# Filter layer: the down rows' 74-column blocks are loaded as 64 and 10 columns of weights, in place of 32, 32 and 10

**Profiler page.** The page is one execution under the profiler, slowest core; times in us unless marked ns, Lnnn a source line. Parts: engine busy times, 40 slices in busy tenths (PEclk is TensorE's granted clock), DMA queues, the critical chain, the costliest instruction groups (busy, mean ns, idle before and its releaser), DMA issues.

```text
span 139.9 us, 6138 instructions; the slowest of 8 cores (137.3 to 139.9 us)
## 1 busy us (share of the span) xinstructions
PE 125.4 (90%) x2733; PEld 87.6 (63%) x2733; DVE 96.9 (69%) x226; ACT 72.0 (51%) x156; POOL 40.2 (29%) x50
## 2 busy tenths in 40 slices
PE   5989999898869988999999899998999999999910
PEld 5974758666656984643469666656688677666300
DVE  6478999999225497497497738874776582747862
ACT  4087888977825356432345086758006604497020
POOL 7567997558281000093000000000000000751000
PEclk9999999999975799999999999999999999999995
DMA  4999800000000000000000000000000110416002
GB/s 132 115 313 204 230 19 5 0 5 9 5 5 5 0 0 5 0 5 0 0 5 0 0 5 5 5 7 5 5 0 0 51 33 5 36 9 42 1 0 77
DMA packets 3786, 4.70 MB, mean 34 GB/s; under 512 B 1520, under 2 KB 2736, under 8 KB 3760
## 3 DMA queue, kind: packets, MB, share of 16 engines
q1 hardware_dynamic: 3760, 4.31, 14.8%
HBM read 3.52 MB, written 0.26 MB: 27 GB/s over the span
## 4 chain that ended last, share of the span: by engine, by line
PE 75%; DVE 13%; ACT 6%; issue 4%; DVEq 0%; ACTq 0%
PE pair L1579 14%; PE pair L994 10%; PE pair L172 9%; PE pair L701 5%; PE pair L691 4%; PE pair L1222 4%; PE pair L1200 4%; PE pair L720 3%; PE pair L1191 2%; PE pair L659 2%; ACT X L587 2%; PE pair L1595 2%; PE pair L1253 2%; PE pair L985 2%; PE pair L1028 2%
## 5 line engine op out<-in xcount | busy, mean ns | idle before, releaser
L1357 POOL TENSOR_TENSOR straight<-column,part_cols 128x512 f32<-128x512 f32 x2 | 2.6, 1278 | 56.7 <-DVE column L1419 55.3
L413 POOL TENSOR_TENSOR X<-X,mx 128x1024 f32<-128x1024 f32 (+1 forms) x10 | 15.8, 1577 | 5.4 <-DVE mx L490 5.3
L994 PE MATMUL pair<-xs,w1s 96*32 96x256 f32 (+1 forms) x216 | 15.9, 451 | 0.3 <-DVE xs L881 0.3
L172 PE MATMUL pair<-ident 128*128 128x128 f32 x98 | 13.7, 295 | 0.2 <-DVE x L506 0.2
L172 PEld LDWEIGHTS pair<-ident 128*128 128x128 f32 x98 | 12.5, 205 | 1.3 <-issue 0.8
L1154 ACT ACTIVATE z<-pair,bias 128x138 f32<-128x138 f32 x32 | 9.4, 378 | 7.0 <-PE pair L1200 6.9
L994 PEld LDWEIGHTS pair<-xs,w1s 96*32 96x32 f32 x216 | 6.9, 110 | 9.2 <-issue 5.4
L1579 PE MATMUL pair<-held_yd,w 32*32 32x512 f32 x128 | 11.6, 601 | 0.0
L610 ACT ACTIVATE PT<-pair 128x512 f32<-128x512 f32 x16 | 8.8, 596 | 4.5 <-PE pair L701 4.4
L486 DVE TENSOR_TENSOR X<-pair,table 128x1024 f32<-128x1024 f32 (+1 forms) x10 | 10.0, 1004 | 1.2 <-PE pair L691 1.1
L1579 PE MATMUL pair<-held_xyd,w 32*32 32x512 f32 x160 | 10.6, 602 | 0.0
(11 more groups left out here) (191 smaller groups left out, 288.6 us busy)
## 6 DMA issues: line engine op xcount, KB each, us to landing
w3p<-in_w3p SPq DMA_DIRECT2D x1, 544.0 KB, 6.5
w3m<-in_w3m SPq DMA_DIRECT2D x1, 544.0 KB, 6.9
xw<-in_xw SPq DMA_DIRECT2D x2, 256.0 KB, 3.4
x<-in_x SPq DMA_DIRECT2D x1, 512.0 KB, 6.9
masks<-in_masks SPq DMA_DIRECT2D x1, 384.0 KB, 6.4
own<-x SPq DMA_DIRECT2D x8, 32.0 KB, 2.0
own_mask<-head_sig SPq DMA_DIRECT2D x8, 32.0 KB, 3.2
out<-y SPq DMA_DIRECT2D x2, 128.0 KB, 2.1
```

Source lines behind the costliest of these rows:

```text
L172: nc.tensor.matmul(bank[:, 0:P], operand, operand, start=True, stop=True)
L413: nc.gpsimd.tensor_tensor(groups(X[j % DEEP], w), groups(X[j % DEEP], w), spread_out(mx[j % DEEP], w), ALU.subtract)\
L994: last = nc.tensor.matmul(acc[half][g][C * b:C * b + C, columns], wts[:, 3 * g + row, :], xs[:, b, rows.start + row:rows.stop + row, :].re ...
```

**Timings so far.**

| | us |
|---|---|
| median of 3 runs | 140.70 (140.57 to 141.29) |
| the profiled execution's own time | 141.89 |
| its span (slowest core, core 7) | 139.9 |
| PE busy in the span | 125.4 (90%) |
| DVE, ACT, POOL busy | 96.9, 72.0, 40.2 |

**Computes.**

```python
up = upsample(plane + bias_c, 2, up_filter)      # 12 taps, rows and columns: 64 -> 138
z  = leaky_relu(up, 0.2) * 2 ** 0.5
out = downsample(z, 2, down_filter)              # 12 taps, rows and columns: 138 -> 64
```

**Modification.** The half of 74 columns is cut into strips of 64 and 10. The 64-wide strip of half t goes to output partitions 64t to 64t + 63, the places that the two 32-wide strips filled. The 10-wide strips keep their places. The loops over the wide strips drop from two to one. The data that is streamed and the results' places are the same. A step has 32 pairs for the down rows and 12 for the rest rows.

```diff
-STRIPS = [slice(0, 32), slice(32, 64), slice(64, HALF)]
+STRIPS = [slice(0, 64), slice(64, HALF)]
...
 def group_of(t, k, own):
 
-    return 2 * t + k if k < 2 else 2 * (1 - t) + own // KINDS
+    return 2 * t if k == 0 else 2 * (1 - t) + own // KINDS
...
-                                        dr[:, TAIL * owns.start:TAIL * owns.stop].rearrange("p (n w) -> p n w", w=TAIL), start=False, stop=k == 2)
+                                        dr[:, TAIL * owns.start:TAIL * owns.stop].rearrange("p (n w) -> p n w", w=TAIL), start=False, stop=k == 1)
 
             for own in range(PLANES):
                 for t in range(2):
-                    for k in range(2):
-                        strip(t, k, own, own == 0)
+                    strip(t, 0, own, own == 0)
             for k in range(KINDS):
                 for t in range(2):
                     for a in range(PAIRS):
-                        strip(t, 2, KINDS * a + k, False)
+                        strip(t, 1, KINDS * a + k, False)
             for t in range(2):
-                for k in range(2):
-                    rest(t, k, range(PLANES))
+                rest(t, 0, range(PLANES))
             for t in range(2):
                 for a in range(PAIRS):
-                    last = rest(t, 2, range(KINDS * a, KINDS * (a + 1)))
+                    last = rest(t, 1, range(KINDS * a, KINDS * (a + 1)))
             last.then_inc(s["g_done"], 1)
```

**Predicted.** The prediction took TensorE to bound the filter layer's steps: at most 0.03 us gained a step, 0.2 us over eight, weighed against a less likely unhidden-load rival at 142.0 us. It forecast 140.8 us, range 139.8 to 142.2.

**Effect.** Change in run time: +1.2%.

| | before | after |
|---|---|---|
| median of the runs, us | 141.22 (6 runs, in turn with those after) | 142.22 (6 runs) |
| ratio after / before | 1 | 1.0116, 95% interval 1.0081 to 1.0152 |
| the profiled execution's own time, us | 141.89 | 142.32 |
| its span (core 7), us | 139.9 | 140.6 |
| PE busy, us | 125.4 | 127.0 |

A forecast was written before the change was run, and what follows sets the result against it.

The forecast's parts named there:

- a change within 0.5% being the likeliest: Whole kernel: chance 0.45 of a time within 0.5%, against 0.22 for faster and 0.33 for slower by over 0.5%.
- TensorE bounds the steps: Filter layer: matmul groups follow each other without idle time; the down rows' 48 loads and matmuls start over 0.70 us.
- a step's change counts eight times: Filter layer: what one step loses or gains counts eight times in the kernel.
- streaming, and not the loads or their count, sets the pace of the strips: Down rows: 16 64-wide matmuls stream in 0.44 us, against 0.46 us for the 32 before; nearly no time goes.
- a step would gain up to 0.03 us: Down rows, with a little off the rest rows' 16 pairs: at most 0.03 us a step, 0.2 us over eight.
- four switches a step between group sizes: Filter layer steps: four switches between 64-wide and 32-wide groups would add to the load rival's cost; no size given.
- a 64-column load that no longer hides: Down rows: 25 ns in each of 8 rounds, 0.2 us a step less 0.04, kernel 142.0 us; smaller but real chance.

**Why the time rose, and where the prediction failed.**

The prediction was 140.8 us, a change within 0.5% being the likeliest. The kernel became 1.2% slower.

The main cause: with blocks of 64 and 10 columns TensorE alternates between output groups of 64 and of 32 partitions (a 10-wide block takes a group of 32), three times in each of the eight steps where it never did before. Such a passage costs about 0.15 us. A step's period, from its start to the next one's, went from 2.24 to 2.69 us. With one passage (the down rows' strips alone 64 wide, or all blocks 64 wide but put together by width) it measured 2.41 or 2.42, with two (the rest rows alone 64 wide) 2.55, with three (the change) 2.69. Reordering the change's own wide matmuls so that only one passage is left took the kernel from 1.0116 of the old time to 0.9968 (interval 0.9932 to 1.0003).

By the Trainium skill, TensorEngine Tiling (Array Packing), section Tiling Modes, changing the tiling mode, and not just the tile, drains TensorE. The traces agree: behind the last 64-wide matmul 152 ns pass before the first 10-wide one starts, where rounds of one width follow every 58 ns.

- **The forecast that TensorE bounds the steps, and that a step's change counts eight times, held but for one wait.** The period changed by just what the down rows and rest rows did (0.26 + 0.17 us on the core shown, whose period went from 2.26 to 2.69). The exception is the last step, told below.
- **The forecast that streaming, and not the loads or their count, sets the pace of the strips held.** Rounds of four 32-wide matmuls follow every 56 ns and rounds of two 64-wide ones every 58. From its first to its last start a step's set of wide strips took 435 ns before and 463 after, so half of the wide instructions went and none of their time.
- **The conclusion drawn from it, that a step would gain up to 0.03 us, failed.** The sum priced each width by itself and gave the passages between them no term. The text did mention four switches a step between group sizes, as an addition to a rival and without a price; there are three. The missing term is nearly all of what a step lost, 0.43 to 0.45 us, about 3.5 us over eight. The single starts show it: gaps of 152, 149 and 143 ns stand where 36, 35 and 11 stood, and the wide rest rows take 85 ns from first start to last, where they took 48. That is 0.40 us. Most of the rest is the wide strips' 28 ns.
- **The strongest rival named was a 64-column load that no longer hides, 0.2 us a step less 0.04, and 142.0 us.** The time came out close to it (142.2) by coincidence, and the mechanism was not this one. It would put every kernel with 64-wide strips at a period of 2.40 us, which is near what two of them measured (2.41 and 2.42), but the same wide loads with three passages gave 2.69, and 64-wide rest rows alone, with four wide loads a step, gave 2.55. Nor are the strips where the time went: their wide rounds cost 28 ns a step more than before, not 160.
- **Less than half of the 3.5 us shows in the time, and the prediction had no term for what gave it back.** About 0.35 us is a wait for ScalarE ahead of the last step's down rows, which the longer step covers: the row of before has `[0.37 <-ACT zr L1154]` at 97.90 us, and after it is gone. The layer took 23.10 us on the mean core before, from its first up-columns matmul to the first transpose behind it. If each part of it took only as long as on the core where that part was shortest, it would be 22.0 us. Of the other 1.1 us, 0.65 stand as idle time at waits for instructions. About 0.23 come with the same waits, since idle time begins only when the matmuls in flight have ended, 0.1 to 0.2 us after the last start. The rest is smaller delays, most of them on the cores that had these waits. After the change no core shows such a wait. 22.0 + 3.5 - 0.35 is 25.15, and 25.17 was measured. So the mean stretch rose by 2.07 us, and the timed runs by about 1.6. The other 0.4 us is within what two profiled executions differ ahead of the layer, where nothing was changed (76.7 and 75.9 us on the mean core).

Whether the waits vanish because there are fewer instructions, or because the steps last longer, wasn't told apart. That they are waits for instructions is itself read from the traces and not tested by a run: each ends 1.24 to 1.58 us after the end of a 16 KB block on the instruction queue. With 60 pairs and a period of 2.55 us two cores still waited, with 48 pairs and 2.41 us none did. That speaks for the count, but no run held one of the two fixed.

By the Trainium skill, Runtime: NRT & Kernel Launch, section Instruction fetch mechanics, the sequencer fetches its next 16 KiB page while it executes the current one, and the cost of crossing a boundary is mostly hidden. The traces show the same blocks, and differ on the cost where 64 short pairs stand in 0.8 us, and there the measurement decides: up to 0.83 us for one wait before the change, and 1.54 us on one core over the layer.

**What to carry to other kernels.**

When matmuls are packed beside each other in output groups of 32 or 64 partitions, count how often their sequence changes the group size, since each change held up this kernel by 0.15 us, as much as some ten of its 32-column matmuls take. Put all matmuls of one size together, or keep one size throughout. Fewer and wider loads won nothing by themselves where streaming was the bound. But the kernels with 48 or fewer pairs a step, where 64 stood before, no longer had the layer's waits for instructions, up to 1.5 us a core, so it is worth looking in every core's trace, not in the slowest one's alone, for idle time put down to issue.

**What the runs showed of the hardware that was not expected.**

- The price of a passage does not show as idle time. The PE row had 0.0 idle before these groups in the steps shown of every kernel, because a matmul of 64 columns lasts 219 ns and covers the 152 ns without a start. Only starts, and the distance between groups in the timeline, show it. The same holds for a wait for instructions: on the core with 0.83 us of idle time that step's down rows took 1.05 us longer than on an undisturbed core.
- TensorE's waits for instructions fall on the same places of the program on each core and differ in length: at the down rows of an early step 0.29, 0.56, 0.83, 0.29 and 0.29 us on five cores, none on the other three. Together with the waits at the rest rows of a later step, up to 0.73 us on six cores, they spread the layer's stretch over 2.1 us between the cores of one launch before. After, with none of them, it is 0.01 us.
